# Edge chains built once, keys compared out of PSUM, and counts added to the table straight from PSUM

## What was changed

The add of the counting loop takes its second operand from the PSUM bank that the product wrote, and ScalarE's copies `a_evac` with their buffers are gone; TensorE may reuse a bank when the add has read it. In the key stage VectorE compares two of four key banks straight in PSUM and ScalarE copies the other two (and the tail) as before. ScalarE collects 10 gather batches in the key stage and 2 after it (before: 5 ahead of it, 16 in it, 3 after it), the rest without anything between; the clearing of the table's end is cut into pieces. The flags and links of the edge chains are built ahead of the key stage, in arrays shared by the maximum and the sum; the second backward scan runs over the forward result, so that each value comes out complete, and exponentials, weights and transposes go by head. The first row blocks are loaded as soon as the gathers are stored and collected, `x` later, and the bias products are spread between the heads.

```diff
             def compare(g):
+                for j in range(PG // 2):
+                    dve.wait_ge(s["kb_mm"], PG * g + j + 1)
+                    v.tensor_scalar(KO[g % 3][:, 512 * j:512 * j + SFULL * P], PS[j][:, 0:SFULL * P], pcol[:, 0:1], None, ALU.is_equal)\
+                     .then_inc(s["oht"], 1)
                 dve.wait_ge(s["kc_ev"], kc_total(g + 1))
-                w = KOW if g < GTAIL else PG * SFULL * P
-                v.tensor_scalar(KO[g % 3][:, 0:w], KO[g % 3][:, 0:w], pcol[:, 0:1], None, ALU.is_equal).then_inc(s["oht"], 1)
+                half = KO[g % 3][:, PG // 2 * 512:KOW if g < GTAIL else PG * SFULL * P]
+                v.tensor_scalar(half, half, pcol[:, 0:1], None, ALU.is_equal).then_inc(s["oht"], 1)
...
             def add_step(i, st, off):
-                dve.wait_ge(s["a_ev"], i * AU + (st + 1))
+                dve.wait_ge(s["a_mm"], i * AU + (st + 1))
                 dve.wait_ge(s["a_add"], i * AU + (st + 1))
                 dst = ADJ[:, :, bass.ds(off, KW)]
-                v.tensor_tensor(dst, dst, EV[st % AS], ALU.add).then_inc(s["a_add"], 1)
+                v.tensor_tensor(dst, dst, PS[4 + st % 4][:, 0:R2 * KW].rearrange("p (r k) -> p r k", r=R2), ALU.add).then_inc(s["a_add"], 1)
...
                 pe.wait_ge(s["a_oh"], i * AU + (st + 1))
                 if st >= 4:
-                    pe.wait_ge(s["a_ev"], i * AU + (st - 3))
+                    pe.wait_ge(s["a_add"], i * AU + (st - 2))
                 mm(PS[4 + st % 4][:, 0:R2 * KW], OHS[st % AS], OHK[st % AS], start=True, stop=True).then_inc(s["a_mm"], 1)
...
+            def segment_totals(n, over, op, none):
+
+                v.memset(CIF[:, 0:1], none)
+                v.memset(CIB[:, Q - 1:Q], none)
+                dve.wait_ge(s["tail_mm"], 2 * n + 1)
+                link(v.tensor_tensor_scan(CRF, NF, PS[5][0:H, :], none, over, op))
+                v.tensor_tensor(CIF[:, 1:Q], CRF[:, 0:Q - 1], NL[:, 1:Q], over).then_inc(s["cin_ready"], 1)
+                dve.wait_ge(s["tail_mm"], 2 * n + 2)
+                link(v.tensor_tensor_scan(CRB[:, ::-1], NB[:, ::-1], PS[4][0:H, ::-1], none, over, op))
+                v.tensor_tensor(CIB[:, 0:Q - 1], CRB[:, 1:Q], NL[:, 1:Q], over).then_inc(s["cin_ready"], 1)
+
+                link(v.tensor_copy(keep, edge(S, 0)))
+                dve.wait_ge(s["cin_mm"], 2 * n + 1)
+                link(v.tensor_tensor(edge(S, 0), keep, carry[0], op))
+                link(scan(FA, S, 0, (over, op), range(H), 0, GR))
+                v.tensor_copy(edge(S, 0), keep)
+                dve.wait_ge(s["cin_mm"], 2 * n + 2)
+                link(v.tensor_tensor(edge(FA, P - 1), edge(FA, P - 1), carry[1], op))
+                link(scan(BA, FA, 1, (over, ALU.max), range(H), 0, GR))
...
-            seg_scan(FA, ALU.max, True, 0, 1)
-            seg_scan(BA, ALU.max, True, 1, 2)
-            flat = lambda ap: ap.rearrange("p h n -> p (h n)")
-            link(v.tensor_tensor(flat(FA), flat(FA), flat(BA), ALU.max))
-            v.tensor_tensor(flat(S), flat(S), flat(FA), ALU.subtract).then_inc(s["exp_ready"], 1)
-            dve.wait_ge(s["exp_done"], 1)
-            seg_scan(FA, ALU.add, False, 0, 3)
-            seg_scan(BA, ALU.add, False, 1, 4)
-            link(v.tensor_tensor(flat(FA), flat(FA), flat(BA), ALU.add))
-            link(v.tensor_tensor(flat(FA), flat(FA), flat(S), ALU.subtract))
-            link(v.reciprocal(flat(FA), flat(FA)))
-            v.tensor_tensor(flat(S), flat(S), flat(FA), ALU.mult).then_inc(s["alpha_ready"], 1)
...
+                forward = scan(FA, S, 0, (ALU.add, ALU.max), range(H), lo, hi)
+                if hi == GR:
+                    forward.then_inc(s["tail_ready"], 1)
+                backward = scan(BA, S, 1, (ALU.add, ALU.max), range(H), lo, hi)
+            backward.then_inc(s["tail_ready"], 1)
+            segment_totals(0, ALU.add, ALU.max, -BIG)
...
+            segment_totals(1, ALU.mult, ALU.add, 0.0)
+            for h in range(H):
+                link(v.reciprocal(BA[:, h, :], BA[:, h, :]))
+                v.tensor_tensor(S[:, h, :], S[:, h, :], BA[:, h, :], ALU.mult).then_inc(s["alpha_ready"], 1)
```

More of the change, by code:

```diff
@@ L59 @@
 NG = P // PG
+OPG = PG // 2 + 1
 AU = 32
@@ L74 @@
 NSLOT = 3
-GC_WAIT, GC_ER, GC_ET = 5, 21, 3
+GC_ER, GC_ET = 10, 2
 LINE = 4
@@ L113 @@
 A_SK = A_OH + AS * (P // 2 + KW)
-A_EV = A_ERS
 A_ET = A_KO
 A_SELT = A_ET + 2 * 4 * P
[L117 to L120, removed]
+A_S = A_RING + 4096
+A_BA = A_S + H * Q
+A_FA = A_ERS
+A_CIN, A_CRF, A_CRB = A_SLO, A_WS, A_WS + Q
+A_FL = A_DJ
+A_NF, A_NL, A_NB = A_SEL + GB * FW, A_F, A_ERS + P * SC * H
 assert A_S >= A_RING + 2 * GB * FW
@@ L123 @@
 B_EARLY = -(-G_EARLY * P // GB)
-A_ROW = A_FL + 4 * Q
 A_OR = 2 * NP
@@ L146 @@
 SPAN = (2048 + 1 - (P - 1)) // P - 1
-assert A_FS + NFS * 2 * FW <= A_END and A_ROW + 5 * Q <= A_END and A_ERS + P * SC * H <= A_END and A_KO + 3 * KOW // 2 <= A_ERW
+assert A_FS + NFS * 2 * FW <= A_END and A_BA + H * Q <= A_FA and A_FA + H * Q <= A_NB and A_NB + Q <= A_END and A_NF + Q <= A_NL and A_CRB + Q <= A_X + (NT - 1) * D and A_CIN + 2 * Q <= A_FL and A_FL + 2 * Q <= A_WS and A_ERS + P * SC * H <= A_END and A_KO + 3 * KOW // 2 <= A_ERW
 def build(nc, rec, x, xT, edge0, w0, a0l, a0r, cols, hrow, wrel, brow, wih, w1, w2, w3, b3, wp1, bp1, wl1, bl1, wr1, wp2, bp2, wl2, bl2, wr2,
@@ L261, in build @@
         OHK = [AR[:, A_OH + k * (P // 2 + KW) + P // 2:A_OH + (k + 1) * (P // 2 + KW)].bitcast(F16) for k in range(AS)]
-        EV = [AR[:, A_EV + k * KW:A_EV + (k + 1) * KW].bitcast(U16).rearrange("p (r k) -> p r k", r=R2) for k in range(AS)]
         W0 = ar(A_W0, 2, R8 * D)
@@ L273, in build @@
         S, FA, BA = ar(A_S, H, Q), ar(A_FA, H, Q), ar(A_BA, H, Q)
-        FL = ar(A_FL, 4, Q)
-        ROW = ar(A_ROW, 5, Q)
+        FL = ar(A_FL, 2, Q)
+        NF, NL, NB, CRF, CRB = (ar(o, Q)[0:H, :] for o in (A_NF, A_NL, A_NB, A_CRF, A_CRB))
+        CIF, CIB = (ar(A_CIN + Q * j, Q)[0:H, :] for j in range(2))
+        UNR = EARLY[0:H, 43 * Q:44 * Q]
         FB, FBf = ar(A_FB, RRING, FW), ar(A_FB, RRING * FW)
@@ L346, in kc_total @@
         def kc_total(n):
-            return PG * n + min(n, GTAIL)
+            return PG // 2 * n + min(n, GTAIL)
         block = ctx.enter_context(nc.Block())
@@ L401, in _ @@
             sp.dma_start(HB[0:1, :], hrow).then_inc(s["ld_hb"], 16)
-            sp.wait_ge(s["als_mm"], H)
             def first_weights():
@@ L408, in first_weights, with load_x @@
                     sp.dma_start(BROW[0:3, D * i:D * (i + 1)], b.broadcast_to([3, D])).then_inc(s["ld_wt1"], 16)
+            def load_x():
+                sp.wait_ge(s["a_add"], STEPS + 1)
+                sp.wait_ge(s["ht_ready"], 1)
+                sp.dma_start(X[:, 0:NT - 1, :], x[0:(NT - 1) * P, :].rearrange("(t p) d -> p t d", p=P)).then_inc(s["ld_x"], 16)
+                sp.dma_start(X[0:NLAST, NT - 1, :], x[(NT - 1) * P:N, :]).then_inc(s["ld_x"], 16)
             for b in range(RBLK):
                 t0, t1 = RB * b, min(RB * (b + 1), TILES)
+                if b == 0:
+                    sp.wait_ge(s["collected"], NGB)
+                if b == (A_S - A_FB) // (RB * FW):
+                    sp.wait_ge(s["als_mm"], H)
                 if b >= NRB:
@@ L422, in _ @@
                     first_weights()
+                    load_x()
             sp.wait_ge(s["m_ev"], 3 * R2 * NC)
@@ L559, in zero @@
                 return a.activation(EARLY[:, lo:hi], ones[:, 0:1].to_broadcast([P, hi - lo]), ACT.Copy, scale=0.0)
-            for b in range(GC_WAIT):
-                collect(b)
             for k in range(NFS):
@@ L570, in _ @@
                     act.wait_ge(s["er_mm"], g - 2)
-                for j in range(PG):
+                for j in range(PG // 2, PG):
                     act.wait_ge(s["kb_mm"], PG * g + j + 1)
@@ L577, in _ @@
                 zero(ZW * g, ZW * (g + 1))
-                if g % 2 == 0:
-                    collect(GC_WAIT + g // 2)
+                if g % 3 == 0 and g:
+                    collect(g // 3 - 1)
             act.wait_ge(s["er_mm"], NG)
-            zero(Z0, ZN).then_inc(s["a_add"], 1)
             for c in range(SC):
@@ L588, in _ @@
                 a.activation(ET[0:n, c % 2, :], PS[4 + c % 2][0:n, :], ACT.Copy).then_inc(s["et_ev"], 1)
[L589 to L600, removed]
-            got = GC_ER + GC_ET
[L602 to L610, removed]
+                z = Z0 + (ZN - Z0) // SC * c
+                cleared = zero(z, z + (ZN - Z0) // SC if c < SC - 1 else ZN)
+                if c % 2:
+                    collect(GC_ER + c // 2)
+            cleared.then_inc(s["a_add"], 1)
+            got = GC_ER + GC_ET
             for b in range(got, B_EARLY):
@@ L619, in _ @@
                  .then_inc(s["lane_ev"], 1)
-            act.wait_ge(s["exp_ready"], 1)
-            a.activation(S.rearrange("p h n -> p (h n)"), S.rearrange("p h n -> p (h n)"), ACT.Exp).then_inc(s["exp_done"], 1)
+            for h in range(H):
```

(142 more changed lines are left out.)

4 lines of the change are left out of this document (removed).

## The computation

```python
# 1875 nodes, 60000 edges sorted by dst, 8 relations, 4 heads of 64
feat_src_e = feat_all[edge_type, edge_src]
feat_dst_e = feat_all[edge_type, edge_dst]
el = jnp.sum(feat_src_e * attn_l[edge_type], axis=-1)
er = jnp.sum(feat_dst_e * attn_r[edge_type], axis=-1)
e = jax.nn.leaky_relu(el + er, negative_slope=0.2)
m = jax.ops.segment_max(e, edge_dst, num_segments=N_NODES)
ex = jnp.exp(e - m[edge_dst])
denom = jax.ops.segment_sum(ex, edge_dst, num_segments=N_NODES)
alpha = ex / denom[edge_dst]
h = jax.ops.segment_sum(alpha[..., None] * feat_src_e, edge_dst, num_segments=N_NODES)
# layers 2 and 3: segment_sum of messages[src] over dst, done in the kernel
# as messages x a dense table of edge counts (src, relation, dst)
```

## Baseline

| stretch, us from the start | what bounds its ends |
|---|---|
| 155.7 to 976.1 | GpSimd's gathers of the feature table, 469 of them, first to last start |
| 204.2 to 435.3 | VectorE's 32 compares of the key stage (L950), first to last start |
| 460.9 to 992.1 | the counting loop: first one-hot (L987) to last add (L994); the first add starts at 475.6 |
| 1004.31 to 1094.85 | leaky ReLU, scans, exponentials, reciprocals on VectorE |
| 1006.83 to 1011.40 | the first of eight sets of four scans (L1057), all within 4.57 to 4.58 us |
| 1099.91 to 1113.07 | 30 bias products (L1572) on TensorE, 13.16 us |
| 1113.07 | first product of the row stage (L1582), which lasts to about 1343 |

### Profiler output for the unedited kernel

One profiled execution on the slowest core, in us unless ns is written; L12 is line 12 of the kernel. 1 busy time (PEld: TensorE's weight loads), 2 busy tenths in 40 slices (PEclk: granted clock), 3 DMA queues, 4 the chain that ended last, 5 costly groups with the idle time before them and its releaser, 6 DMA issues.

```text
span 2084.0 us, 22088 instructions
## 1 busy us (share of the span) xinstructions
PE 1476.1 (71%) x5398; PEld 746.3 (36%) x5398; DVE 1132.8 (54%) x2931; ACT 809.7 (39%) x1220; POOL 525.6 (25%) x517
## 2 busy tenths in 40 slices
PE   5891367567566666667209999788999879989740
PEld 3440234331011111111108777554444454544530
DVE  5400022127788888888897998762171260350536
ACT  1330255426566666676000000035774327147011
POOL 0007645554656666674000000000000000000013
PEclk9995555565555555555557999999999979989965
DMA  3536534443534445453107888400000000000022
GB/s 144 174 139 194 177 131 148 145 146 110 170 124 142 160 154 172 143 160 127 37 0 250 284 269 269 141 0 22 1 1 1 0 31 1 1 0 1 11 53 64
DMA packets 74860, 223.92 MB, mean 107 GB/s; under 512 B 17384, under 2 KB 26516, under 8 KB 74260
## 3 DMA queue, kind: packets, MB, share of 16 engines
q1 hardware_dynamic: 50804, 158.00, 21.4%
q0 software_dynamic: 23968, 64.77, 11.6%
HBM read 140.09 MB, written 82.63 MB: 107 GB/s over the span
## 4 chain that ended last, share of the span: by engine, by line
PE 38%; DVE 14%; issue 4%; ACT 1%; DVEq 1%; DMA 0%; POOL 0%; another core or an unknown queue 0%; SPq 0%; POOLq 0%
PE bank L1643 14%; PE bank L1582 11%; PE bank L1663 2%; DVE arena L1057 2%; PE bank L1715 2%; PE bank L1627 1%; PE bank L1712 1%; PE bank L1611 1%; DVE arena L987 1%; DVE adjacency L994 1%; PE bank L1701 1%; DVE arena L988 1%; PE bank L1726 1%; PE bank L1572 1%; DVE arena L1109 1%
## 5 line engine op out<-in xcount | busy, mean ns | idle before, releaser
L514 POOL DMA_INDIRECT arena<-feat_table,arena x469 | 488.6, 1042 | 430.5 <-issue 244.1
L1528 PE MATMUL bank<-arena 128*128 128x480 f16 x586 | 337.2, 577 | 177.2 <-DVE arena L988 108.8
L596 ACT ACTIVATE arena<-bank 128x480 uint16<-128x480 f32 x586 | 332.6, 572 | 184.7 <-PE bank L1528 136.7
L1643 PE MATMUL bank<-arena 128*128 128x472 f16 x1440 | 294.8, 369 | 12.0 <-DVE arena L1210 8.1
L522 POOL DMA_INDIRECT arena<-al_table,edge_ends x15 | 14.6, 971 | 1045.2 <-DMA al_table<-arena 1040.9
L994 DVE TENSOR_TENSOR adjacency<-adjacency,arena 128x480 uint16 x586 | 234.7, 400 | 62.7 <-issue 40.8
L1582 PE MATMUL bank<-arena 128*128 x966 | 228.8, 393 | 0.9 <-issue 0.4
L1528 PEld LDWEIGHTS bank<-arena 128*128 128x128 f16 x586 | 61.1, 104 | 454.2 <-DVE arena L988 234.1
L1643 PEld LDWEIGHTS bank<-arena 128*128 128x128 bf16 x1440 | 142.7, 99 | 164.0 <-issue 18.3
L988 DVE TENSOR_SCALAR arena<-iota,arena 128x480 f16<-128x480 f16 x586 | 200.3, 342 | 0.0
L1582 PEld LDWEIGHTS bank<-arena 128*128 128x128 f32 x966 | 175.1, 191 | 54.9 <-issue 33.1
(11 more groups left out here) (289 smaller groups left out, 1559.0 us busy)
## 6 DMA issues: line engine op xcount, KB each, us to landing
edge_rows<-arena SPq DMA_DIRECT2D x67, 910.0 KB
arena<-edge_rows SPq DMA_DIRECT2D x117, 520.0 KB, 4.6
feat_table<-arena SPq DMA_DIRECT2D x60, 260.0 KB, 2.1
arena<-feat_table,arena POOLq DMA_INDIRECT x469
arena<-in_w SPq DMA_DIRECT2D x1, 2048.0 KB, 9.7
arena<-in_xT SPq DMA_DIRECT2D x1, 1920.0 KB, 18.2
arena<-in_x SPq DMA_DIRECT2D x1, 1792.0 KB
xt_table<-arena SPq DMA_DIRECT2D x3, 528.0 KB, 3.0
```

Source lines behind the costliest of these rows:

```text
L514: g.indirect_dma_start(out=SLOT[k][:, j, :], out_offset=None, in_=feat_t, in_offset=bass.IndirectOffsetOnAxis(ap=IE[:, GB * b + j:GB * b + ...
L596: a.activation(EV[st % AS].rearrange("p r k -> p (r k)"), PS[4 + st % 4][:, 0:R2 * KW], ACT.Copy)\
L1528: mm(PS[4 + st % 4][:, 0:R2 * KW], OHS[st % AS], OHK[st % AS], start=True, stop=True).then_inc(s["a_mm"], 1)
L1643: ins = mm(PS[4 * fo + j][:, 0:CW], m[:, P * fo:P * (fo + 1)], ch[:, CW * j:CW * (j + 1)], start=(c == 0 and q == 0), stop=(c == n - 1 and ...
```

## Expected

VectorE was taken to set the counting loop's pace; +130 us there, -70 in the key stage and -40 after the loop summed to +20 us, giving 2092 us, range 2045 to 2145.

## On the chip

The edit cost 17.4% of the run time.

| | before | after |
|---|---|---|
| device time, median of 10 | 2074.9 us (2067.21 to 2086.08) | 2437.33 us (2428.14 to 2444.6) |
| span of the profiled execution | 2084.0 us | 2440.2 us |
| first and last key compare, us from the start | 204.2 and 435.3 | 163.6 and 338.4 |
| first and last add of the counting loop | 475.6 and 992.1 | 380.6 and 1306.2 |
| last add to first product of the row stage | 121 us | 159 us |

The ratio is 1.1736, 95% interval 1.1705 to 1.1766. By stages of the two profiles: the loop starts 95 us earlier, takes 409 us longer (925.6 against 516.5), and 39 us more pass from its end to the row stage. That is +353 of the 356 us between the spans.

The account below looks back on a forecast made before the run.

Parts of the forecast that it names:

- +130: Counting loop: slower VectorE steps cost 152 us more over 586 steps, partly hidden in some 100 us of stalls, so +130.
- -70: Key stage: half of ScalarE's copies, no wait for gathers and less gather traffic end it about 70 us earlier.
- -40 us: After the loop: of 121 us from last add to first row product, about 40 go.
- the most likely outcome: Whole kernel: slower by over 1%, chance 0.48; within 1% had 0.36, faster by over 1% 0.16.
- The stall of 26.07 us in the key stage: Key stage before: standstill ahead of one ScalarE copy, where a group that flows takes 4.1 us.
- The cost of the add out of PSUM: Counting loop: reading 480 fp32 counts from PSUM takes about 0.58 us, making a step 0.99 us instead of 0.73.
- 22 us of 152: Counting loop: 586 steps at 0.26 us cost 152 us more, taken as +130 because some stalls hide.
- The key stage's gain: Key stage: starting near 165 us and keeping more than half of its stalls, it ends about 70 us earlier.
- The stretch behind the loop: Last add to first row product: flags, closing sums, round trips, rows and most bias products go or overlap, saving about 40 us.
- The way to the other side: Key stage's stalls vanish, ending it 110 us earlier; loop cost partly hidden (+115): about 2036 us; faster by over 1%, chance 0.16.

## Looking back

### Why the prediction was wrong

The prediction was 2092 us, 2045 to 2145; the kernel took 2437.33. (Its terms of +130, -70 and -40 us on 2070.92 make 2091; the slip of 1 us changes nothing.)

- **The main cause, which the prediction had no term for: gathers without a pause slow VectorE's sequencer, the part of the engine that runs its register and semaphore instructions.** The change takes ScalarE's copies out of the counting loop, so ScalarE collects each gathered batch at once and GpSimd gathers one after another. In that stretch a register or semaphore instruction of VectorE takes 0.7 us in the median instead of 0.02 to 0.10, and a step 4.9 us instead of 0.98. With the collects held to the old schedule, and nothing else changed, the kernel took 2024.18 us (0.9948 of before, where the change is at 1.1736); with GpSimd held instead and the collects left free, 2028.04 us (0.995); the kernel before took 2037 us beside these runs. With the PSUM operand replaced by an array in SBUF the slow stretch stayed (2314.06 us), and with half the bytes in each gather too (2420.84 us). The failed step is the one that put the loop at +130 us on the ground that its stalls would partly hide behind a slower VectorE: they grew, and the loop took 409 us more. What sets it off stood in the change itself: the collects had been spaced by the copies between them.
- **Slower, as the most likely outcome had it, came by luck.** The step that was to make it slower, the add out of PSUM, did not: with the collects held to the old schedule the change is no slower than before (0.9948).
- **The kernel before already showed the effect, and its stalls were taken for waits that a slower VectorE could hide.** Its loop had some 90 us of stalls. One run of gathers in it, 20 in a row from 541.1 to 568.0 us, in three stretches (busy us and instructions of TensorE, weight loads, VectorE, ScalarE and GpSimd, granted clock, DMA share, GB/s):

```profile
541.10:554.00 12.90, 10.11 (x19) 1.87 (x18) 12.90 (x53) 10.04 (x19) 10.46 (x9) 0.50 0.38 117
554.00:568.50 14.50, 3.94 (x8) 0.63 (x7) 5.66 (x22) 4.43 (x9) 10.63 (x12) 0.50 0.64 199
568.50:580.00 11.50, 7.54 (x13) 1.34 (x13) 9.57 (x39) 6.96 (x13) 0.00 (x0) 0.50 0.23 93
```

VectorE does 53 instructions in the first 13 us of gathers, 22 in the next 14.5, and 39 in the 11.5 us after. The stall of 26.07 us in the key stage, which was put down to the gathers' traffic, belongs here too: GpSimd had gathered from 155.7 to 234.9 us without a pause, and TensorE, whose last 20 small products had taken 2.63 us together, made them 0.7 or 1.4 us apart:

```profile
L1491 PEldq FUSED_REGOPS  x20: 6/46/723, 214.8 to 226.4; - x20
...
217.32 0.19 PE L1491 MATMUL bank<-arena 128*128 x1 [0.58 <-issue]
218.01 0.17 PE L1491 MATMUL bank<-arena 128*128 x1 [0.51 <-issue]
219.40 0.17 PE L1491 MATMUL bank<-arena 128*128 x1 [1.22 <-issue]
```

So TensorE's sequencer can be hit as well (723 ns at most in the first row). ScalarE's copy came at 239.73, 5 us after the last of these gathers; that the gathers held up the whole of the 26 us is argued from this order, not shown by a run.
- **The cost of the add out of PSUM was sized right.** 0.58 us was read from an fp32 PSUM copy of 472 columns; the add's turn is 0.56 us, and a step 0.98 where 0.99 was forecast. The Trainium skill, "VectorE: DVE Perf Modes", section "Why PSUM operands drop a tier", has fp32 from PSUM at 1×; by that rule 0.32 us for uint16 from SBUF becoming 0.56 is the lost mode, and the trace agrees. Yet with the collects on the same schedule on both sides it costs next to nothing: 2024.18 us with it and 2017.21 with the copies put back. The loop with copies has a step of 0.73 us but outruns the gathers, which then bunch and stall VectorE (596 us for 431 us of steps); the loop with the PSUM add needs 609 us for 576 of steps. The forecast let stalls hide 22 us of 152; between these two runs they hide some 130.
- **The key stage's gain was undersized.** Forecast was a loop starting 70 us earlier; it started 95 us earlier, and 107 to 118 in the six other runs with this key stage (first add at 357.4 to 368.4 us against 475.6), whether the collects were free or held. The reasons given were half of ScalarE's copies, no wait for gathers ahead of them, and fewer gathers in the stage; none was tried alone.
- **The stretch behind the loop would give 40 us, and did so only without late batches.** With the collects held to the old schedule 81 us pass from the last add to the first row product, where before it was 121. In the change it is 159: ScalarE stops collecting at batch 55 to wait for products that TensorE makes only after the loop, GpSimd stands still from 766 us on, and the remaining gathers run from 1311 to 1392 us with everything waiting. That order of collects stood in the kernel before too, where it did no harm, and wasn't thought through for the change. It costs little on balance: with all collects free the kernel took 2417.56 us, as those batches then slow the loop instead.
- **The way to the other side** (thinner gather traffic, a key stage 110 us shorter, 2036 us) had the right size for the key stage, and missed that the gathers left over there return in the loop, without a pause.

Why gathers in a row slow a sequencer stays open. In the loops of the kernel before and of the one with the copies put back it mostly begins after 12 to 21 us of them. With the copies put back, where a run lasts 29 us, it ends within some 1 us of the last gather; in the change, after gathers of over 400 us with at most 0.86 us between batches, only 25 us later: the last gather ends at 766.5 and the long gaps go on until 791, when no data moves any more:

```profile
775.00:792.00 17.00, 2.29 (x5) 0.50 (x5) 4.46 (x14) 0.00 (x0) 0.00 (x0) 0.50 0.00 0
```

That looks like a backlog that has to drain; whether the gathers' descriptors, their completions or the stores that go with each batch fill it wasn't tried. The loading of code is an unlikely reason: the instruction queues carried five packets in 360 us of the slow stretch.

The Trainium skill, "SBUF — State Buffer", section "SBUF: two separate sides", tells of the reverse: a VectorE instruction in a two-port mode or with two inputs in SBUF and a GpSimd one that reads SBUF lock each other out. The trace agrees as far as it goes: between 400 and 760 us a gather takes 1148 ns in the median with the copies put back, where the add has two inputs in SBUF, and 946 with the add out of PSUM and collects on the same schedule.

```profile
L522 POOL DMA_INDIRECT arena<-feat_table,arena x226: 945/1148/1301, 400.2 to 759.1; - x113
L521 POOL DMA_INDIRECT arena<-feat_table,arena x227: 940/946/1142, 400.0 to 759.1; - x114
```

It isn't the cause of the slow stretch: there a gather keeps its 949 ns, and VectorE is the one that is late, in instructions that touch no data.

### What to carry to other kernels

An engine that does filler work between other duties may be the throttle of something else: before taking its work away, ask what it paced and what will then run at full rate beside the critical engine. Indirect gathers of GpSimd belong spread over a loop whose engine runs register and semaphore instructions at each step; a pause of 2.2 to 3.1 us after each batch of seven was enough here, while 0.85 us between the batches did not end the slow stretch of the change. In the profile the sign is idle time "issue" ahead of an engine whose instructions are as quick as ever, with its sequencer's instructions at a fixed long time. Look for it in the kernel before as well: stalls that come back after each run of gathers are no slack.

### What the runs showed of the hardware

- Sequencer instructions of VectorE have two speeds: 21 ns (wait), 45 ns (addition) and 104 ns (register work ahead of the add) in the median, or 697, 703 and 701 under unbroken gathers; TensorE's product and VectorE's own operations keep their times (0.56 and 0.65 us).
- TensorE's sequencer shows the same 0.7 us in the key stage of the kernel before (723 ns at most), and none of it in the slow loop (32 and 51 ns).
- The state depends on how long gathers run without a pause, not on their mean rate alone: 369 gathers in 615 us with a pause after nearly each batch leave VectorE idle for 27 us, 369 in 604 us in bunches for 153.
- Halving the bytes (202 to 101 GB/s) changes nothing of it: 697 and 698 ns for the same wait.
- A gather of GpSimd takes 1148 ns in the median beside adds from SBUF and 946 beside adds out of PSUM.
